# The last row's expert stage in another order of tiles

## What was changed

TensorE issues the first two steps of a tile's base product directly behind its `route`, then the transposes of the next tile and the low-rank transpose of the tile before, then the other two steps, and then the low-rank product of the tile before. The item list gives the banks in the new order. VectorE's list has `norm_f(LAST)` ahead of `add_1(LAST + 1)`, and `pick`, `weigh`, `norm_f` and `add_base` shifted against each other; ScalarE copies the low-rank part of tile 1 ahead of the exponential of tile 2. The same operations on the same data are issued; GpSimd's list is as it was.

```diff
@@ item list
-        for step, t in (("ft", 0), ("fr", 0), ("ft", 1), ("fr", 1), ("ft", 2), ("fr", 2), ("fl", 0), ("ff", 0),
-                        ("ft", 3), ("fr", 3), ("fl", 1), ("ff", 1), ("fl", 2), ("ff", 2), ("fl", 3), ("ff", 3)):
+        for step, t in (("ft", 0), ("fr", 0), ("ft", 1), ("fr", 1), ("ft", 2), ("fl", 0), ("ff", 0), ("fr", 2),
+                        ("ft", 3), ("fl", 1), ("ff", 1), ("fr", 3), ("fl", 2), ("ff", 2), ("fl", 3), ("ff", 3)):
@@ TensorE
-                def expert_base(n):
+                def expert_base(n, first=0, last=KT):
                     m = item_at["ff", n]
-                    pe.wait_ge(f_xT, n + 1)
-                    if n >= LAST:
-                        pe.wait_ge(acc_ok, CH * UNITS - TILES + n + 1)
-                    bank_free(m)
-                    for k in range(KT):
+                    if first == 0:
+                        pe.wait_ge(f_xT, n + 1)
+                        if n >= LAST:
+                            pe.wait_ge(acc_ok, CH * UNITS - TILES + n + 1)
+                        bank_free(m)
+                    for k in range(first, last):
                         pe.matmul(bank_of[m][:, :], f_xnT(n)[:, k, :], base[:, k, :], start=(k == 0), stop=False)
@@ TensorE, behind the slots
                 turn_f(LAST)
                 pe.wait_ge(ss_ok, UNITS)
                 pe.wait_ge(yi_ok, NPAIR)
                 route(LAST)
+                expert_base(LAST, 0, 2)
                 turn_f(LAST + 1)
+                expert_base(LAST, 2, KT)
                 pe.wait_ge(y_ok, NPAIR)
-                route(LAST + 1)
-                expert_base(LAST)
-                turn_f(LAST + 2)
-                route(LAST + 2)
-                turn_low(LAST)
-                expert_low(LAST)
-                turn_f(LAST + 3)
-                route(LAST + 3)
-                expert_base(LAST + 1)
-                turn_low(LAST + 1)
-                expert_low(LAST + 1)
-                expert_base(LAST + 2)
-                turn_low(LAST + 2)
-                expert_low(LAST + 2)
-                expert_base(LAST + 3)
-                turn_low(LAST + 3)
-                expert_low(LAST + 3)
+                for t in range(1, CH):
+                    route(LAST + t)
+                    expert_base(LAST + t, 0, 2)
+                    if t + 1 < CH:
+                        turn_f(LAST + t + 1)
+                    turn_low(LAST + t - 1)
+                    expert_base(LAST + t, 2, KT)
+                    expert_low(LAST + t - 1)
+                turn_low(TILES - 1)
+                expert_low(TILES - 1)
@@ ScalarE
                 copy_xT(LAST + 3)
+                copy_lowT(LAST + 1)
                 exp_gap(LAST + 2)
-                copy_lowT(LAST + 1)
                 exp_gap(LAST + 3)
@@ VectorE
                 stats_f(LAST + 2)
+                norm_f(LAST)
                 add_1(LAST + 1)
-                norm_f(LAST)
                 stats_f(LAST + 3)
-                add_1(LAST + 2)
                 norm_f(LAST + 1)
                 pick(LAST)
+                add_1(LAST + 2)
+                weigh(LAST)
+                norm_f(LAST + 2)
+                pick(LAST + 1)
                 add_1(LAST + 3)
-                norm_f(LAST + 2)
-                weigh(LAST)
-                pick(LAST + 1)
+                weigh(LAST + 1)
                 norm_f(LAST + 3)
                 pick(LAST + 2)
-                weigh(LAST + 1)
                 add_base(LAST)
+                weigh(LAST + 2)
                 pick(LAST + 3)
-                weigh(LAST + 2)
-                add_base(LAST + 1)
                 scale_fo(LAST)
                 weigh(LAST + 3)
+                add_base(LAST + 1)
                 add_base(LAST + 2)
```

## What the kernel has to compute

```python
def ffn(x, gate_w, base_w, base_b, lora_A, lora_B):      # E, K, R = 8, 2, 16
    gate_logits = jnp.einsum('bsd,ed->bse', x, gate_w)
    weights, selected = jax.lax.top_k(gate_logits, K)
    weights = jax.nn.softmax(weights, axis=2)
    result = jnp.einsum('bsd,od->bso', x, base_w) + base_b
    w_full = jnp.sum(jax.nn.one_hot(selected, E) * weights[..., None], axis=2)
    low = jnp.einsum('bsd,erd->ebsr', x, lora_A)
    lora_out = jnp.einsum('ebsr,eor,bse->bso', low, lora_B, w_full)
    return result + SCALING * lora_out

x = x + layernorm(mixer(layernorm(x), ...))               # x: (4, 512, 512)
x = x + layernorm(ffn(layernorm(x), ...))
```

## Where the time went without the edit

| | us |
|---|---|
| time, median of 3 runs | 3359.11 (3358.08 to 3360.46) |
| profiled execution, its own time | 3359.49 |
| its span in the trace | 3357.3 |
| last product of the mixer ends (TensorE) | 3305.76 |
| first transpose of the last row's experts | 3314.81 |
| last low-rank product ends | 3349.47 |
| last operation of VectorE ends | 3354.47 |

### One profiled run, no edit

One profiled execution on the slowest core, in us unless ns is written; L12 is line 12 of the kernel. 1 busy time (PEld: TensorE's weight loads), 2 busy tenths in 40 slices (PEclk: granted clock), 3 DMA queues, 4 the chain that ended last, 5 costly groups with the idle time before them and its releaser, 6 DMA issues.

```text
span 3357.3 us, 58514 instructions
## 1 busy us (share of the span) xinstructions
PE 3281.5 (98%) x19408; PEld 2681.8 (80%) x19408; DVE 2377.6 (71%) x4138; ACT 2617.4 (78%) x5075; POOL 1818.8 (54%) x1613
## 2 busy tenths in 40 slices
PE   7999999999999999999999999999999999999996
PEld 5888888878878778888888878888788887788884
DVE  6767677777677766677677776777767777666665
ACT  7999999889777777777777767777877777777781
POOL 3777777776545545444445544455444455444453
PEclk9999999999999999999999999999999999999998
DMA  6777787767755555655665555566566565566660
GB/s 226 267 269 270 267 276 268 253 245 252 233 198 187 184 193 197 202 196 190 199 199 195 195 174 192 200 202 205 194 190 203 188 198 183 179 201 205 200 198 24
DMA packets 240168, 696.33 MB, mean 207 GB/s; under 512 B 29952, under 2 KB 67072, under 8 KB 239744
## 3 DMA queue, kind: packets, MB, share of 16 engines
q1 hardware_dynamic: 239872, 692.60, 61.7%
HBM read 577.13 MB, written 115.34 MB: 206 GB/s over the span
## 4 chain that ended last, share of the span: by engine, by line
PE 91%; DVE 6%; issue 1%; ACT 1%; DMA 0%; POOL 0%; DVEq 0%; POOLq 0%; SPq 0%; ACTq 0%
PE pA L587 44%; PE pO L657 21%; PE pY L612 7%; PE pW L623 5%; PE pW L636 5%; PE pW L598 4%; DVE conv L1127 1%; PE pA L758 1%; PE pY L681 1%; PE pW L671 1%; DVE prev L1150 0%; PE pO L758 0%; DVE wf L1371 0%; ACT S L910 0%; DVE raw L1340 0%
## 5 line engine op out<-in xcount | busy, mean ns | idle before, releaser
L587 PE MATMUL pA<-xT,Wc 128*128 128x512 f32 x6876 | 1726.5, 400 | 7.4 <-DVE xT L1240 3.8
L587 PEld LDWEIGHTS pA<-xT,Wc 128*128 128x128 f32 x6876 | 1251.3, 189 | 257.6 <-issue 5.4
L657 PE MATMUL pO<-Wo,gT 128*128 128x512 f32 x3072 | 778.6, 402 | 7.5 <-issue 6.1
L1127 DVE SCALAR_TENSOR_TENSOR conv<-pA,par,conv 128x511 f32<-128x511 f32 x954 | 711.7, 746 | 55.6 <-ACT conv L869 32.8
L657 PEld LDWEIGHTS pO<-Wo,gT 128*128 128x128 f32 x3072 | 567.4, 189 | 139.3 <-issue 20.7
L1565 POOL TENSOR_TENSOR y<-y,yi 128x384 f32<-128x384 f32 x256 | 266.4, 1041 | 719.1 <-DVE yi L1193 719.1
L910 ACT ACTIVATE S<-S,tok 128x128 f32<-128x128 f32 x2048 | 627.8, 389 | 8.3
L1550 POOL TENSOR_TENSOR xw<-xdt,tok 128x384 f32<-128x384 f32 x256 | 215.5, 842 | 476.2 <-DVE xdt L1175 476.1
L894 ACT ACTIVATE sgate<-pA 128x512 f32<-128x512 f32 x255 | 150.8, 591 | 403.8 <-POOL y L1570 403.4
L1162 DVE TENSOR_TENSOR S<-S,Gm 128x1024 f32<-128x1024 f32 x256 | 452.6, 1768 | 6.7 <-ACT S L917 6.7
L1574 POOL TENSOR_TENSOR gT<-y,gT 128x512 fp32r<-128x512 f32 x256 | 375.0, 1465 | 107.8 <-ACT gT L949 101.0
(11 more groups left out here) (185 smaller groups left out, 3617.9 us busy)
## 6 DMA issues: line engine op xcount, KB each, us to landing
Wc<-scratch_wc SPq DMA_DIRECT2D x432, 512.0 KB, 5.9
S<-scratch_cum SPq DMA_DIRECT2D x256, 512.0 KB, 4.5
Wo<-scratch_wo SPq DMA_DIRECT2D x192, 512.0 KB, 4.2
scratch_wc<-Wc SPq DMA_DIRECT2D x144, 512.0 KB, 4.4
EC<-scratch_ec SPq DMA_DIRECT2D x512, 96.0 KB, 2.9
scratch_wo<-Wo SPq DMA_DIRECT2D x64, 512.0 KB, 4.6
raw<-in_wc SPq DMA_DIRECT2D x73, 256.0 KB, 4.4
base<-in_wc SPq DMA_DIRECT2D x71, 256.0 KB, 4.2
```

The costliest lines, as they stand in the source:

```text
L587: mm = pe.matmul(bank_of[n][:, :], Wc[:, w % NW, wl, k, :], xT[:, (u // GROUPS) % 2, xl, k, :], start=(m == 0), stop=(m == 3 * KT - 1))
L657: mm = pe.matmul(pO[c][:, :], gT[:, gl, c * P:(c + 1) * P], Wo[:, q % NO, wl, :], start=(p == 0 and m == 0), stop=(p == XC - 1 and m == 2))
L1127: ins = dve.scalar_tensor_tensor(out=conv[:, t % 2, s:], in0=bank_of[n][:, 0:SEQ - s], scalar=tap_of(kind, q, TAPS - 1 - s), in1=conv[:, t ...
```

## Measured

Change in run time: -0.16%.

The changed kernel takes 3352.9 us (median of 22 runs, 3350.94 to 3355.64) against 3359.14 us (22 runs, 3356.89 to 3360.51) of the kernel before. The ratio is 0.9984 with a 95% interval of 0.9978 to 0.9989. The medians lie 6.2 us apart; the ratio says 5.4 us. The profiled execution took 3352.95 us, its span is 3350.7 us.

What follows compares the result with a forecast made beforehand. TensorE and VectorE were to bound the last row's end by turns, TensorE from about 3320.8. Terms -1.9 - 3.4 - 1.5 + 1.4 = -5.4 us gave 3353.7 us, between 3351.2 and 3356.6.

Steps and rivals of the forecast that it cites:

- The earlier start: Tile 0's second normalization on VectorE, put ahead of the next add, starts about 1.9 us sooner.
- The gaps: TensorE's gaps while ScalarE copies go: 0.89 us once, 0.37 about three times, 0.73 twice; some 3.4 us.
- The reason given for the closed gaps: TensorE's gaps during ScalarE's copies go because half a base product stands behind each; some 3.4 us.
- The clock: TensorE's rise to 2.4 GHz comes at 3320 instead of 3326; about 3 us less at half speed, worth 1.5 us.
- a rise some 5 us after TensorE's last gap: TensorE, busy without a gap from about 3314.9, reaches 2.4 GHz at 3320, as it rose some 5 us after its last gap.
- What is given back at the end: VectorE's last adds and moments queue up, and the 1.49 us scaling beside GpSimd's add stays; 1.4 us is lost.
- the sum for TensorE: Earlier start, closed gaps and earlier clock together end TensorE's last product 6.8 us sooner.
- the time ahead of the change stays: The 3300 us before the last row's changed end should stay as they were.
- The other side: ScalarE's exponential for tile 0 waits behind tile 1's copy, later turns wait for VectorE; about 3361 us, slower at 4%.

## Afterwards

### Why the prediction was right, and which of its steps were off

**The outcome.** The forecast was 3353.7 us; 3352.9 us was measured, with a ratio of 0.9984. It also called the gain just short of 0.2%, and it is 0.16% to 0.19%. But the sum is nearer than its parts, and that is luck: in the part that was changed 7.9 us were gained and not 5.4. Taken off the time before, 7.9 us would give 3351.2 us, the lower edge of the stated range.

**The main cause.** The gain comes from the lists of TensorE and VectorE being reordered to fit each other, so that TensorE meets no wait of over 0.2 us from the first route to the last but one low-rank product, and starts 2 us sooner. From the first moments of the last row to VectorE's last operation the kernel before took 47.2 us and the changed one 39.2. With TensorE's, ScalarE's and the banks' order alone it was 44.8 us, with VectorE's list alone 46.4: 2.3 and 0.8 us alone, 7.9 together. The other 4.8 us (of which some 1.0 is a clock that happened to rise late in the run with TensorE's order alone) exist only when both are there, since each list alone runs into waits for the other engine (TensorE for the weighing, 0.49, 0.93 and 1.53 us; or TensorE for a normalization, 1.06 us, beside the old gaps of 0.73). With all of the change but the early normalization of tile 0 the stretch was 41.2 us: so 3.6 us of the 7.9 come when the rest of VectorE's list joins TensorE's order, and 2.0 more from the early start. Each of these lengths is one execution and can be off by about 1 us.

**The earlier start.** The forecast took 1.9 us for putting the second normalization of tile 0 ahead of the next add. That was right: it starts 4.97 us after the first moments instead of 6.93, and with that one line put back the stretch grew by 2.0 us, 39.2 to 41.2.

**The gaps.** Closing TensorE's gaps (0.89 us once, 0.37 three times, 0.73 twice) was put at 3.4 us. They did close, and a new one of 0.15 us opened, so about 3.2 us of waiting went. But the price was too small, as the forecast had no term for what a gap costs beyond its own length. A group of matmuls that starts after a gap also takes up more of the chain: the low-rank product 1.12 us behind a wait and 0.86 us in an unbroken stream (three of them), the route 1.17 and 0.93 (three, priced at the high clock). That adds 3 x 0.26 + 3 x 0.24 = 1.5 us.

**The reason given for the closed gaps.** The forecast said that they go because half a base product stands behind each copy. This step failed. With the base product in one piece behind the turn and the low-rank transpose the kernel took 3353.04 us, as much as with the halves, and had no gap either. What hides a copy is that its user comes a round later in TensorE's list; the halves are not needed for it. They even hold back the turn of tile 1, and so the normalization of tile 2, for which TensorE then waits 0.15 us (0.59 us for four transposes, elsewhere 0.44).

**The clock.** The forecast put the rise at 3320 instead of 3326, said that about 3 us less of the work would run at half speed, and priced that at 1.5 us. This term was too small. Behind the first route, which runs at the low clock in both kernels, the chain of the kernel before has 0.87 + 2.15 + 3.29 = 6.3 us at the low clock (a turn, a route, and the base product up to the rise) and that of the changed kernel 1.5 us: 4.8 us less. Against the same pieces at the high clock (turn 0.44, route 1.17, base product 3.43, half 1.72) that is 3.1 us lost before and 0.8 now, 2.3 us gained. The trace does show the rise at 3320, but the exact match is chance: the forecast placed it 12.7 us after the first moments, it came 11.3 us after them, and this execution reached them 1.4 us later. The step behind it, a rise some 5 us after TensorE's last gap, is not a constant either: it was 5.4 us in the kernel before and 3.7 in the changed one, and 3.8 and 5.9 us in two kernels with the changed order on TensorE and the same late start (the changed kernel with the early normalization undone, and TensorE's order alone).

If the clock is kept high altogether the difference is smaller. With added matmuls the changed kernel needed 36.9 us, and the kernel before would need an estimated 43.5, which leaves 1.3 us of the 7.9 to the clock. A reason for the missing 1.0 us is seen in the kernel before with added matmuls: TensorE, now faster, waits 0.39 us for VectorE's normalization of tile 1, which starts 10.4 us after the first moments in the kernel before and 8.6 us in the changed one. By either measure the clock was a part, not the main cause.

**What is given back at the end.** 1.4 us were forecast, 1.1 measured: from the last low-rank product to the end of VectorE's last operation 5.0 us before, 6.1 us now. VectorE takes up the last product 0.9 us late. The scaling of the last tile took 1.49 us in both, against 0.52 us for the tile before it in the kernel before, where GpSimd adds nothing meanwhile; GpSimd adds another tile at that time. The page "GPSIMD Engine Reference" of the Trainium skill (section 1, Specifications) says that GpSimd shares its SBUF interfaces with VectorE, with contention for VectorE instructions in a 2-port mode or with two SBUF inputs; the two durations fit that, though no run here shows in which mode the scaling ran.

**What cancelled.** The forecast's four terms (1.9 earlier, 3.4 of gaps, 1.5 of clock, 1.4 given back) sum to 5.4 us; the stretch shortened by 7.9. The chains of the two traces account for it: 1.9 us of earlier start, 3.2 of waiting, 1.5 of restarts behind gaps, 2.3 of clock, less 1.1 given back, in all 7.8. So TensorE's last product ended 9.0 us sooner after the first moments, and not 6.8; the step that failed is the sum for TensorE, which had no term for restarts and one too small for the clock. Against that, the profiled execution reached the first moments 1.4 us later. The forecast's sentence that the time ahead of the change stays does not hold for single executions: in the eight traces of this case the first moments start between 3307.0 and 3311.1 us. The medians of the two kernels differ by 6.2 us, and why they differ by less than 7.9 stays open, as one trace of each can't say how much of it is the part ahead. So a term-by-term sum of a few microseconds can be checked in the trace, but the time of the whole kernel can't tell its parts.

**The other side.** The forecast's way to a slower kernel began as told: ScalarE's exponential of tile 0 came only after the copy of tile 1, and VectorE stood idle for it, 1.88 us. Each later turn did not wait for it, though: the delay ended in the 0.15 us above.

### What to carry to other kernels

When several engines work through fixed lists at a tail, change the lists together: put each engine's step where the partner's new order needs it, and expect a list changed alone to bring little. Let the consumer of a copied tile come one round later before cutting products into pieces; here the cut added nothing. Measure such a tail from an event that both kernels share, take more than one execution of it where the clock rises inside it, and look at who sets the end afterwards: here VectorE does from the last route on, so more speed on TensorE alone behind that point should bring nothing.

### What the runs showed of the hardware that was not expected

A restart costs time beyond the gap. At the high clock two matmuls of the low-rank product take up 1.12 us of the chain when they come after a wait, and 0.86 us in a stream. In the timeline, whose ends are modelled, the group itself lasts 1.12 and 1.02 us; the rest comes from the stream, in which it starts 0.16 us before the group ahead of it ends (3328.11 against 3328.27 in the changed kernel).

In these traces a scaling on VectorE that started during an add of GpSimd ended about 0.3 us after that add, wherever in it the scaling began. In the changed kernel:

```profile
3341.28 1.26 POOL L1606 TENSOR_TENSOR acc<-acc,raw 128x512 f32<-128x512 f32 x1
...
3341.88 0.95 DVE L1325 TENSOR_SCALAR acc<-acc,f_mv,f_rs 128x512 f32<-128x512 f32 x1
...
3345.66 1.26 POOL L1606 TENSOR_TENSOR acc<-acc,raw 128x512 f32<-128x512 f32 x1
3345.74 1.48 DVE L1325 TENSOR_SCALAR acc<-acc,f_mv,f_rs 128x512 f32<-128x512 f32 x1 [0.71 <-POOL f_rs L1601]
```

The two adds end at 3342.54 and 3346.92, the two scalings at 3342.83 and 3347.22. A third pair ends at 3344.74 and 3345.03, and the last one of the kernel before at 3353.47 and 3353.75. So the scaling seems to stand still until the add is through, and takes 0.73, 0.95 or 1.48 us by how early it met it.

The low clock also appears, in some executions, in the middle of the kernel. A window of the kernel before and then of the changed kernel, whose code is the same there:

```profile
720.00:725.00 5.00, 1.60 (x15) 1.01 (x11) 4.93 (x9) 4.35 (x9) 3.52 (x3) 1.00 0.33 115
```

```profile
720.00:725.00 5.00, 1.60 (x7) 1.25 (x6) 4.93 (x9) 4.10 (x8) 3.26 (x3) 0.75 0.40 128
```

In both TensorE is idle for 3.4 of the 5 us, yet the clock fell in one and not in the other. The page "TensorE: Matmul & The Clock Gate" of the Trainium skill (Part 1) says that how many matmuls run cold varies from run to run of one kernel; the traces agree in that equal idle time had different outcomes here, and in the last stage two kernels with the same list on TensorE and the same start had the rise 13.4 and 15.5 us after the first moments. This may be a part of the 4.7 us over which the 22 runs of the changed kernel spread; that share was not measured.

Whether added matmuls pay depended on the gaps behind them. Six of them kept the clock high to the last product in the changed kernel, where TensorE waited 0.34 us before the first turn and 0.89 us before the first route, and which then took 3350.0 us; in the kernel before, where it waited 2.28, 0.89 and 0.39 us, it fell again and the time stayed at 3359.14 us.
